# Gated cross-attention and routed experts on one core: five waits and steps put in another order

## The diff under test

`dve` is VectorE, `pool` is GpSimd, `pe` is TensorE. The wait for the constants moves ahead of `centre()`; `high_rows` moves ahead of `scales`; `full_pairs` moves from step 14 to step 13; the output product waits for the low part at its start and takes all high weights, then all low weights, then the low hidden part, in 17 matmuls as before; the scatter of the last sequence moves ahead of one `add_rows`.

```diff
@@ gpsimd, for i in range(SLOTS + 1)
                 if i + 1 in AT_PAIR:
                     second_deviations(AT_PAIR[i + 1])
+                if i == len(AT_PAIR):
+                    scatter(B - 1)
...
                 if i >= 2 and pair(i - 2):
                     add_rows(i - 2, 1)
-                if i - 1 in AT_PAIR:
+                if i in range(1, len(AT_PAIR)):
                     scatter(AT_PAIR[i - 1])
                 if i >= 1:
                     add_rows(i - 1, 0)
@@ tensor, to_output
-                pe.wait_ge(s_hi, i + 1)
+                pe.wait_ge(s_lo, i + 1)
                 at_least(pe, s_y_copied, t)
-                parts = [(c, w_part, c) for w_part in range(2) for c in range(KF)]
-                parts += [(KF, 0, KF), (KF, 1, KF)] + [(KH + c, 0, c) for c in range(KF)]
+                parts = [(c, 0, c) for c in range(KH)] + [(c, 1, c) for c in range(KH)] + [(KH + c, 0, c) for c in range(KF)]
                 for q, (c, w_part, r) in enumerate(parts):
-                    if q == 2 * KF:
-                        pe.wait_ge(s_lo, i + 1)
                     ins = pe.matmul(...)
@@ vector
         def _(dve):
+            dve.wait_ge(s_const, CONSTS)
...
             centre()
-            dve.wait_ge(s_const, CONSTS)
             for n in range(-2, B):
...
+                if n in AT_STEP:
+                    high_rows(AT_STEP[n])
                 if live(n):
                     dve.wait_ge(s_ssq, n + 1)
                     half_exp = halves[:, k:1 + 2 * k, e]
                     scales(half_exp, ssq_ps[:, 0:1 + k], w_scale[:, 0:1 + k], s_half, s_scale, n)
-                if n in AT_STEP:
-                    high_rows(AT_STEP[n])
...
-                if n == COUNT_STEP + 1:
+                if n == COUNT_STEP:
                     full_pairs()
```

## The computation

```python
h = layernorm(x)
Q, K, V = ctx @ wq, h @ wk, h @ wv            # per sequence, 256 x 256
x = x + tanh(g_xattn) * softmax(Q @ K.T) @ V
t = layernorm(x)                              # 4096 rows
scores = t @ Wg.T                             # 8 experts
top_scores, top_idx = top_k(scores, 2)
y_e = (silu(t @ W1[e].T) * (t @ W2[e].T)) @ W3[e].T
x = x + tanh(g_ffn) * sum(top_scores[k] * y_{top_idx[k]} for k in range(2))
```

## Baseline

| | before |
|---|---|
| median of three runs (range) | 604.07 us (600.83 to 604.37) |
| the profiled execution: its time, its span | 600.83 us, 598.9 us |
| granted TensorE clock, mean | 0.995 |
| TensorE matmul busy | 570.4 us (95%) |
| VectorE busy | 327.5 us (55%) |
| ScalarE busy | 329.6 us (55%) |
| GpSimd busy | 259.8 us (43%) |
| chain that ended last, TensorE's share | 79% |
| last tile: product copied out until | 593.42 us |
| last scatter-add, issued at | 594.67 us, after 2.39 us of waiting for the add before it |

### One profiled run, no edit

How to read it: one execution, slowest core, us unless ns; L and a number is a source line. 1 busy time by engine, 2 the same in 40 slices (tenths; PEclk the granted TensorE clock), 3 DMA queues, 4 the chain that set the end, 5 groups by cost and what they waited for, 6 DMA issues and landing times.

```text
span 598.9 us, 14784 instructions
## 1 busy us (share of the span) xinstructions
PE 570.4 (95%) x4765; PEld 502.4 (84%) x4765; DVE 327.5 (55%) x861; ACT 329.6 (55%) x473; POOL 259.8 (43%) x244
## 2 busy tenths in 40 slices
PE   5999999899899999989999999999999999999995
PEld 4787888788788889878898898898898899888783
DVE  3589788888878786864334334334334334333332
ACT  3887988789774554343444444434435435444442
POOL 4057374637347777633333333332332432433323
PEclk9999999999999999999999999999999999999998
DMA  7577687767523333442332332232322223223322
GB/s 247 188 228 240 194 252 257 236 192 225 156 75 104 84 76 87 112 122 43 47 65 38 47 59 45 46 55 48 47 49 53 43 49 59 38 37 46 58 35 26
DMA packets 52371, 61.50 MB, mean 103 GB/s; under 512 B 7632, under 2 KB 46160, under 8 KB 52304
## 3 DMA queue, kind: packets, MB, share of 16 engines
q1 hardware_dynamic: 34656, 38.15, 21.3%
q0 software_dynamic: 13296, 18.23, 17.9%
q10 hardware_dynamic: 4352, 4.20, 2.0%
HBM read 36.90 MB, written 23.66 MB: 101 GB/s over the span
## 4 chain that ended last, share of the span: by engine, by line
PE 79%; DVE 8%; DMA 4%; issue 3%; ACT 3%; SPq 1%; POOL 1%; POOLq 0%; ACTq 0%; DVEq 0%; another core or an unknown queue 0%
PE psum L927 36%; PE psum L959 21%; PE psum L802 10%; PE psum L936 4%; PE psum L856 3%; DMA w_in<-in_W3T 2%; PE psum L795 2%; PE psum L840 2%; DMA w_in<-in_W1T 1%; DVE w_lo L1061 1%; PE psum L945 1%; ACT w_hi L675 1%; DVE w_lo L1068 1%; DVE xa L1139 1%; DVE mask L1172 1%
## 5 line engine op out<-in xcount | busy, mean ns | idle before, releaser
L599 POOL DMA_INDIRECT out<-w_in,id_s x71 | 128.4, 1809 | 234.8 <-ACT w_in L750 121.7
L927 PE MATMUL psum<-arena,w_hi 128*128 128x256 f16 x1408 | 211.3, 273 | 1.1 <-issue 1.0
L927 PEld LDWEIGHTS psum<-arena,w_hi 128*128 x1408 | 137.0, 98 | 17.3 <-issue 1.4
L927 PE MATMUL psum<-arena,w_lo 128*128 128x256 f16 x704 | 134.4, 273 | 0.0
L682 ACT ACTIVATE arena<-psum 128x1024 f16<-128x1024 f16 (+1 forms) x39 | 36.9, 947 | 97.5 <-PE psum L856 88.8
L567 POOL DMA_INDIRECT rows_by_expert<-xn2r,slot_i x64 | 74.8, 1168 | 25.2 <-issue 20.8
L1352 DVE SCALAR_TENSOR_TENSOR arena<-psum,h_unit,arena 128x1280 f32<-128x1280 f32 x32 | 49.6, 1550 | 63.7 <-PE psum L927 63.7
L927 PEld LDWEIGHTS psum<-arena,w_lo 128*128 x704 | 68.9, 98 | 8.0
L802 PE MATMUL psum<-arena 128*128 128x256 f32 x256 | 63.9, 394 | 1.1 <-ACT arena L690 0.3
L726 ACT ACTIVATE arena<-psum,w_unscale 64x256 f32<-64x256 f32 x32 | 15.0, 468 | 88.3 <-PE psum L927 86.2
L959 PE MATMUL psum<-w_hi,arena 128*128 x396 | 59.4, 273 | 2.1 <-issue 1.1
(11 more groups left out here) (182 smaller groups left out, 883.7 us busy)
## 6 DMA issues: line engine op xcount, KB each, us to landing
xa<-rows_by_expert SPq DMA_DIRECT2D x71, 136.0 KB
w_in<-in_W1T SPq DMA_DIRECT2D x8, 704.0 KB
w_in<-in_W3T SPq DMA_DIRECT2D x8, 640.0 KB
w_in<-in_W2T SPq DMA_DIRECT2D x8, 640.0 KB, 5.0
arena<-in_ctxT SPq DMA_DIRECT2D x16, 256.0 KB
xa<-in_x SPq DMA_DIRECT2D x16, 256.0 KB, 6.3
out<-xa ACTq DMA_DIRECT2D x16, 256.0 KB
out<-w_in,id_s POOLq DMA_INDIRECT x71, 4.5
```

The source lines that it names most:

```text
L599: pool.indirect_dma_start(out=out[:, :], out_offset=bass.IndirectOffsetOnAxis(ap=id_s[:, t8:t8 + 1], axis=0), in_=y_s[:, t8 % 4, :], in_of ...
L927: ins = pe.matmul(flat_ps[:, j * N2:(j + 1) * N2], w12[w_part][:, c, bass.ds(e * (2 * H) + j * P, P)], xg_t[:, k, x_part, c, :], start=(q ...
```

## On the chip

The kernel now needs 0.69% more time.

| | before | after |
|---|---|---|
| median of ten runs (range) | 604.56 us (600.83 to 607.06) | 609.17 us (604.24 to 613.29) |
| ratio to before, 95% interval | | 1.0069 [1.0043, 1.0097] |
| the profiled execution: its time, its span | 600.83 us, 598.9 us | 606.95 us, 605.1 us |
| granted TensorE clock, mean of the profiled execution | 0.995 | 0.993 |
| TensorE matmul busy | 570.4 us | 573.3 us |

The changed kernel is 0.69% slower, about 4.2 us (the medians of the ten lie 4.6 us apart). The profiled execution of before is the fastest of its ten, so the 6.2 us between the two spans overstate the difference.

The account below looks back on a forecast made before the run. The prediction took TensorE, busy for 95% of the span, to bound the kernel. Its terms, 1.3 - 2.6 + 2.5 + 0.6 + 0.1 = +1.9 us on 604.1, gave about 606 us; it forecast 605.5 us, range 600.5 to 610.

Parts of the forecast that it names:

- No change: Whole kernel: time within 1% of before, chance 0.83; faster by over 1% 0.05, slower by over 1% 0.12.
- The wait for the first gathered rows goes: Early pairs: the plan, made a step earlier, releases the gather early enough that TensorE no longer waits, -2.6 us.
- The exponent of step 14 comes late: Step 14: plan and high rows delay VectorE's exponent from 148.94 to 152.4 us; router products wait, about +2.5 us.
- the two nearly cancel: Early pairs and step 14: the saved gather wait, -2.6 us, against the new exponent wait, about +2.5 us.
- The high rows in the other nine steps: High rows ahead of scales: free where VectorE waits, up to half a microsecond where it is late; +0.6 us in all.
- The later start: Kernel start: VectorE waits for constants before centring, TensorE starts about 1.4 us later, the weight load hides little; +1.3 us.
- The output product: Last tile: products end about 1.1 us later, but the last scatter-add waits for the one before anyway; +0.1 us.

## Review

### Why the prediction was right on the outcome, and which of its steps were not

The main cause of the 4.2 us: in step 14 two pieces of VectorE work, the plan of the early pairs (2.6 us, moved from a step later) and the high rows (0.7 us), stand in a row ahead of a 0.15 us instruction, the exponent, on which TensorE's router product waits. TensorE stands still for 2.59 us there, as long as it had waited before for the first gathered rows (2.56 us), and its clock is low behind this wait as it was behind that one; and waits of 1.7 us for the last attention steps are new. So the wait that went bought nothing. From the sum of squares of step 14 to the second turning of gathered rows TensorE took 28.3 to 30.0 us in the six profiles with the plan in its old place, 29.0 to 31.9 us in the three with the early plan and without the high rows ahead in step 14, and 31.3 and 32.7 us in the two with both. Compared with the kernel before, the cost is mostly waiting and not clock, as far as means can tell: over 43 executions of the changed kernel the mean granted clock is 0.9914, over those of the kernel before, on three chips, 0.9904 to 0.9919. These two moves and nothing else, made on the kernel before, took a ratio of 1.0056 [1.0035, 1.0077]; the rest of the change took 0.9999 [0.9978, 1.0020]. Putting back either one gave 0.9992 or 0.9988, and putting the high rows back in that one step gave 1.0017, against 1.0069 for the whole change.

- "No change, 605.5 us, 600.5 to 610": measured 609.17 us, slower by 0.69%, inside 1% and inside the range, near its upper end. The sum was +1.9 us, which gives 606.0 (the forecast was put half a microsecond lower), and the measured difference +4.2 us: right in direction, short by half. The range held, but its terms were off in both directions, the start too high, the price of step 14 and the last tile too low, so that it came this close is in part luck.
- The wait for the first gathered rows goes, -2.6 us: right. It was gone in every kernel with the early plan, and the stretch up to the first gathered rows shrank by 2.7 us. Missed was what stood behind it: TensorE then waited 1.7 us for the last attention steps on VectorE and ScalarE, where the kernel before had not waited. VectorE's last attention rows held it for 0.8 to 1.2 us in all five kernels with the early plan and in none of the other six. With the plan alone moved the two waits were 1.7 us as well, and they came on top of 1.9 us for the exponent, so that move alone saved no waiting at all.
- The exponent of step 14 comes late, and the router product waits about 2.5 us: right, 2.59 us. The step that failed here is its price, "the two nearly cancel". The two waits do, but from the sum of squares of step 14 to the second gathered rows the changed kernel needs 31.3 us (150.49 to 181.80) in place of 28.6 (147.94 to 176.58), 2.7 us more. Of these 1.9 us are waits, all of them behind step 14. The clock was left out on both sides, and that is worth little here: behind the wait of step 14 it costs 1.8 us (eight products took 3.47 us in place of 1.97, the router products 1.22 in place of 0.95), behind the gather wait before it had cost 1.4 us (2.92 in place of 1.95, 1.01 in place of 0.61). It decides whether the early plan pays, though: in the three kernels in which the wait of step 14 was 1.9 us the mean granted clock was 0.9935 to 0.9945, in the two in which it was 2.6 us 0.9901 and 0.9914. By 600 us times the difference of 0.9938 (the plan moved alone) and 0.9901 (both moved) it is about 2.2 us, an estimate.
- The high rows in the other nine steps, "+0.6 us": mis-sized as a wait. The router products of five of them waited 3.1 us together. But with the high rows moved alone the ratio was 1.0015 [0.9988, 1.0042], and how much of the 3.1 us stays, alone or behind the early plan, is not resolved.
- The later start, "+1.3 us": this step failed. TensorE did start 1.0 us later, and the kernel with this edit alone took 0.9997 [0.9976, 1.0018], at most 1.1 us more. The prediction had let the load of the first expert weights hide little. ScalarE waited 2.24 us for that load in the kernel before and 1.31 us with the later start, and a step on TensorE waited 1.2 us for ScalarE's squares in both; that the 1.0 us is absorbed there is a reading, as single profiles differ by more than that at this point.
- The output product, "+0.1 us" at the last tile and nothing before: the times cannot tell (with it and the last scatter changed alone 1.0016 [0.9995, 1.0038], with the later start besides 0.9999), but the trace shows the term mis-sized. From the ninth to the thirty-second slot the changed kernel runs a constant 5.40 us behind the kernel before, so the steady state pays nothing. At the last tile the wait grew from 0.99 to 2.15 us, the last copy ends 1.2 us later, and the last scatter-add is now released by it. The prediction had counted 1.25 us of room there, from the end of the copy to the add. But the add starts only 0.77 us after the copy that releases it (600.03 to 600.80 us), so the room was 0.5 us, and some 0.7 us are lost in the profiled pair.
- The low clock in slots 6 and 7: in the changed kernel's profile TensorE waits 3.81 us there behind VectorE's plan of the late slots and loses another 1.6 us of clock; the kernel before waited 2.08 us and lost none. The same low clock appeared in the profile with the constants' wait alone, where the slots are untouched, and neither appeared with the high rows put back (1.67 us of waiting, full clock), so it is not laid to the change.

The Trainium skill, page "TensorE: Matmul & The Clock Gate", section "Part 1: The HAM clock gate", says that the clock has two states, 1.2 and 2.4 GHz, and that one kernel counts a different number of slow products at its start from run to run. The traces agree on the two states: eight products of one shape take 1.9 to 2.0 us at full clock and 3.76 where it was low throughout. In the middle of the kernel, too, executions differ: the mean granted clock of the changed kernel's runs from 0.984 to 0.999. The same page, in the section "Architectural detail: the array is 16× 32×32, not 1× 128×128", says that ScalarE and VectorE take their queue strictly in order. The trace agrees: the sum of squares lay ready from 150.8 us and was read at 154.86 us, with instructions in between that did not need it.

Open: how much of the joint cost is clock and how much is the wait is separated only by estimate. The two moves alone sum to 1.0018 and together give 1.0056, and the intervals of the single ones reach 0.25% to either side; that they cost only together rests on the two kernels with one of them put back. Part of that is clock: with the plan early and a wait of 1.9 us in step 14 the mean granted clock is higher than the kernel before's by 0.002 to 0.004, which by 600 us is 1.1 to 2.5 us, an estimate, and hides as much waiting. At equal clock the early plan alone would cost about 0.2%, and with the high rows put back in step 14 alone the kernel would still lose about 0.6%, so the waits of the other nine steps are not shown to be free.

### What to carry to other kernels

In a strict queue, look for the shortest instruction that another engine waits for, and count what stands ahead of it in the step where two moves meet, not move by move: either alone cost nothing here that could be measured (0.03% and 0.15%), and both cost 0.6%. When a wait is taken away, look for the next wait behind it (1.7 us here), and price the products behind the old and the new wait at the clock that the trace shows there, because the same slow stretch can be lost or kept with it. And when room at an end is counted, take off the time from the releasing instruction to the start of the next (0.77 us here).

### What the runs showed of the hardware that was not expected

- A wait of TensorE of 1.9 to 2.9 us in otherwise full work was followed by the lower clock in some executions and not in others: behind 1.87 us in the profile with the plan alone moved the eight products took 3.76 us, behind 1.87 us in the one with the high rows put back in step 14 alone 1.97 us, and behind 2.90 us (the gather wait, with the output product changed alone) 1.95 us.
- Over the executions of the changed kernel the mean granted clock ran from 0.984 (613.3 us) to 0.999 (604.2 us): much of the scatter between runs of one kernel goes with the clock (correlation with the time -0.77 over 43 executions).
- The plan is 16 small instructions on one row, of 0.15 to 0.21 us each, and takes 2.63 us (150.55 to 153.18 us), more than three times the 0.73 us of two 128x256 passes.
